# Moving the experts' first bias and maximum from VectorE to ScalarE, with one multiply for both halves

### What is the reference?

```python
logits = jnp.einsum('bsh,he->bse', x, gate_w) + gate_b
topk_vals, topk_idx = jax.lax.top_k(logits, K)
topk_weights = jax.nn.softmax(topk_vals, axis=-1)
mask = jax.nn.one_hot(topk_idx, E, dtype=topk_weights.dtype)
weights = jnp.einsum('bske,bsk->bse', mask, topk_weights)
h = jax.nn.relu(jnp.einsum('bsh,ehf->bsef', x, w1) + b1)
expert_out = jnp.einsum('bsef,efh->bseh', h, w2) + b2
return jnp.einsum('bseh,bse->bsh', expert_out, weights)
```

### What was edited?

ScalarE gets a new task, `relu_hidden`: it reads a bank, adds the bias and takes the maximum with zero, one instruction for each half, and writes the buffer `scaled`. VectorE then multiplies both halves in that buffer, in place, by the shares, in one instruction. ScalarE's rounding keeps its place in the chain and becomes a plain copy, and VectorE's low part becomes a subtraction without the maximum. The banks are given back to TensorE by ScalarE. TensorE's program is the same but for that wait.

```diff
-            def scale_hidden(n, e, f):
+            def scale_hidden(n, e):
 
                 x = NE * n + e
-                if f == 0:
-                    if e == 0:
-                        dve.wait_ge(spread_in[n], 16)
-                    if x >= 3:
-                        dve.wait_ge(sm["x_lo"], x - 2)
-                dve.wait_ge(sm["x_up"], 2 * x + f + 1)
-                dve.scalar_tensor_tensor(out=scaled[x % 3][:, f, :], in0=hidden_bank[f][:, 0:S],
-                                         scalar=C.eb1[:, e, f:f + 1], in1=spread[n % 2][:, e, :],
-                                         op0=ALU.add, op1=ALU.mult).then_inc(sm["x_scaled"], 1)
+                if e == 0:
+                    dve.wait_ge(spread_in[n], 16)
+                dve.wait_ge(sm["x_relued"], 2 * x + 2)
+                dve.tensor_tensor(scaled[x % 3][:, :, :], scaled[x % 3][:, :, :],
+                                  spread[n % 2][:, e:e + 1, :].broadcast_to([128, 2, S]), ALU.mult).then_inc(sm["x_scaled"], 1)
...
-                dve.scalar_tensor_tensor(out=mid[x % 3][1][:, :, :], in0=scaled[x % 3][:, :, :], scalar=0.0,
-                                         in1=mid[x % 3][0][:, :, :].bitcast(F32), op0=ALU.max, op1=ALU.subtract)\
-                   .then_inc(sm["x_lo"], 1)
+                dve.tensor_tensor(mid[x % 3][1][:, :, :], scaled[x % 3][:, :, :], mid[x % 3][0][:, :, :].bitcast(F32),
+                                  ALU.subtract).then_inc(sm["x_lo"], 1)
...
+            def relu_hidden(n, e, f):
+
+                x = NE * n + e
+                act.wait_ge(sm["x_up"], 2 * x + f + 1)
+                if f == 0 and x >= 3:
+                    act.wait_ge(sm["x_lo"], x - 2)
+                act.activation(scaled[x % 3][:, f, :], hidden_bank[f][:, 0:S], ACT.Relu,
+                               bias=C.eb1[:, e, f:f + 1]).then_inc(sm["x_relued"], 1)
+
             def high_parts(n, e):
-                act.wait_ge(sm["x_scaled"], U * n + 2 * e + 2)
+                act.wait_ge(sm["x_scaled"], NE * n + e + 1)
                 if NE * n + e >= 3:
                     act.wait_ge(sm["x_down"], NE * n + e - 2)
-                act.activation(mid[(NE * n + e) % 3][0][:, :, :], scaled[(NE * n + e) % 3][:, :, :], ACT.Relu).then_inc(sm["x_hi"], 1)
+                act.activation(mid[(NE * n + e) % 3][0][:, :, :], scaled[(NE * n + e) % 3][:, :, :], ACT.Copy).then_inc(sm["x_hi"], 1)
...
             for s in STEPS:
                 stage(s - 4, J.hidden, 0)
+                stage(s - 7, relu_hidden, 7, 0)
+                stage(s - 7, relu_hidden, 7, 1)
                 stage(s - 7, high_parts, 6)
                 stage(s - 5, expert_rows)
+                stage(s - 6, relu_hidden, 0, 0)
+                stage(s - 6, relu_hidden, 0, 1)
                 stage(s - 4, J.hidden, 1)
                 key_stage(s - 3, J.scale_output)
                 stage(s - 7, high_parts, 7)
                 key_stage(s - 2, J.turned_rows)
                 stage(s - 5, second_over_first)
+                stage(s - 6, relu_hidden, 1, 0)
+                stage(s - 6, relu_hidden, 1, 1)
                 stage(s - 4, J.hidden, 2)
                 stage(s - 4, J.hidden, 3)
                 stage(s - 6, high_parts, 0)
+                stage(s - 6, relu_hidden, 2, 0)
+                stage(s - 6, relu_hidden, 2, 1)
                 stage(s - 6, high_parts, 1)
...
             def first_layer(n, e, f):
...
                 if u >= 2:
-                    pe.wait_ge(sm["x_scaled"], u - 1)
+                    pe.wait_ge(sm["x_relued"], u - 1)
```

### What does the profiler show before the change?

The page is one execution under the profiler, slowest core; times in us unless marked ns, Lnnn a source line. Parts: engine busy times, 40 slices in busy tenths (PEclk is TensorE's granted clock), DMA queues, the critical chain, the costliest instruction groups (busy, mean ns, idle before and its releaser), DMA issues. The chain is left out here.

```text
span 411.1 us, 8702 instructions; the slowest of 8 cores (403.2 to 411.1 us)
## 1 busy us (share of the span) xinstructions
PE 333.6 (81%) x3007; PEld 278.4 (68%) x3007; DVE 266.0 (65%) x937; ACT 207.5 (50%) x429; POOL 113.5 (28%) x215
## 2 busy tenths in 40 slices
PE   0599968988889988899888797644588999998991
PEld 0599854866667766667666686433366789997990
DVE  7335445677667676677776675341237889999980
ACT  1145032777778777788777673423043354443430
POOL 5300021243444443444332315161234302010000
PEclk9999967799999899999999988956599999999996
DMA  4972423233322222212111100000000113031300
GB/s 74 154 122 75 147 67 89 76 119 98 104 77 87 91 77 86 63 53 55 44 47 52 62 2 1 2 1 0 1 2 0 51 61 112 2 111 36 103 16 14
DMA packets 32421, 25.02 MB, mean 61 GB/s; under 512 B 7146, under 2 KB 31059, under 8 KB 31865
## 3 DMA queue, kind: packets, MB, share of 16 engines
q1 hardware_dynamic: 31222, 23.78, 21.6%
q10 hardware_dynamic: 1155, 0.68, 0.9%
HBM read 14.01 MB, written 0.60 MB: 36 GB/s over the span
## 5 line engine op out<-in xcount | busy, mean ns | idle before, releaser
L664 DVE TENSOR_REDUCE att_negm<-bank 99x2 f32<-99x394 f32 x128 | 69.7, 565 | 23.0 <-PE bank L959 20.9
L839 ACT ACTIVATE att_E<-bank 99x396 f32<-99x396 f32 (+1 forms) x128 | 59.2, 503 | 21.8 <-PE bank L944 21.1
L944 PE MATMUL bank<-qst,kst 114*99 114x198 f32 (+1 forms) x256 | 51.8, 301 | 1.2 <-ACT att_E L839 0.8
L959 PE MATMUL bank<-kst,qst 112*99 112x198 f32 x256 | 49.7, 287 | 1.3 <-DVE att_negm L664 0.8
L944 PEld LDWEIGHTS bank<-qst,kst 114*99 114x99 f32 (+1 forms) x256 | 35.7, 181 | 11.7 <-issue 5.0
L959 PEld LDWEIGHTS bank<-kst,qst 112*99 112x99 f32 x256 | 35.1, 173 | 7.6 <-issue 4.1
L576 POOL TENSOR_TENSOR att_ve<-att_mv,eps 99x2 f32<-99x2 f32 x16 | 3.1, 197 | 95.8 <-DVE att_mv L678 95.8
L979 PE MATMUL bank<-att_E,vblk 98*32 98x198 f32 (+1 forms) x512 | 28.8, 343 | 0.9 <-ACT att_E L839 0.9
L979 PE MATMUL bank<-att_E,oblk 98*32 98x198 f32 (+1 forms) x512 | 28.5, 340 | 0.0
L350 PE MATMUL bank<-emb_w,emb_img 112*98 112x128 f32 x128 | 24.3, 357 | 4.7 <-ACT emb_img L191 4.7
L350 PEld LDWEIGHTS bank<-emb_w,emb_img 112*98 112x98 f32 x128 | 23.2, 267 | 4.8 <-issue 4.8
(11 more groups left out here) (220 smaller groups left out, 828.4 us busy)
## 6 DMA issues: line engine op xcount, KB each, us to landing
qst<-att_parts SPq DMA_DIRECT2D x96, 49.5 KB, 2.3
kst<-att_parts SPq DMA_DIRECT2D x96, 49.5 KB, 2.3
tail_spread<-weights_dram SPq DMA_DIRECT2D x4, 1096.0 KB, 5.6
emb_img<-in_x_dram SPq DMA_DIRECT2D x12, 196.0 KB, 8.9
tail_ew<-in_L_ffn_w_dram SPq DMA_DIRECT2D x16, 128.0 KB, 2.3
layers_fc<-in_L_tok_fc_w_dram SPq DMA_DIRECT2D x1, 512.0 KB
layers_fc<-in_L_tok_fc_w_dram SPq DMA_DIRECT2D x2, 256.0 KB
tail_w<-in_L_attn_w_dram SPq DMA_DIRECT2D x2, 256.0 KB
```

Of the source, the lines that this page charges most:

```text
L664: dve.tensor_reduce(negm[p][:, c_, g::PAIRS], src, AX.X, ALU.max, negate=True).then_inc(maxed, 1)
L839: act.activation(E[c_][0:nk, g, :, :], score_bank[u % 2][0:nk, 0:2 * NTP].rearrange("p (j t) -> p j t", j=2), ACT.Exp, scale=HD ** -0.5).t ...
L944: mm = pe.matmul(score_bank[u % 2][0:nk, j * NTP:(j + 1) * NTP], kst[q4][j][0:GUARD + 2, g, c_ * CP:c_ * CP + nk], qst[q4][0:GUARD + 2, g, :],
L959: mm = pe.matmul(max_bank[u % 2][0:CP, j * NTP:(j + 1) * NTP], qst[q4][0:GUARD, g, c_ * CP:(c_ + 1) * CP], kst[q4][j][0:GUARD, g, :], star ...
```

### What were the times without the change?

| what | value |
|---|---|
| median of 3 runs | 411.73 us |
| profiled execution: time, span of its slowest core | 412.95 us, 411.1 us |
| TensorE matmul busy, of the span | 333.6 us (81%) |
| VectorE busy | 266.0 us (65%) |
| ScalarE busy | 207.5 us (50%) |
| GpSimd busy | 113.5 us (28%) |
| spans of the eight cores | 403.2 to 411.1 us |
| expert work in the span, roughly | 330 to 402 us |

### Did it help?

The edit cost 2.8% of the run time.

The changed kernel takes 423.82 us (median of 4 runs, 422.34 to 425.38); the kernel before, 412.22 us (4 runs). The ratio is 1.0277, with a 95% interval of 1.0234 to 1.0319: slower by about 11.6 us. The forecast had the sign, but 413.0 us and a range that ends at 417.0.

What follows compares the result with a forecast made beforehand. The prediction took TensorE to set the pace where the change acts, with VectorE level. It summed -1 (TensorE gaps closed) + 1 (MLP tasks) + 0.7 (end) + 0.6 (full ScalarE) = +1.3 us: 413.0 us, within 409.4 to 417.0.

Steps and rivals of the forecast that it cites:

- the sign: Whole kernel: +1.3 us, so slower; chances 0.16 for faster, 0.46 for the same, 0.38 for slower.
- TensorE sets the pace: Expert stretch, 380 to 390 us: TensorE busy 10.00 of 10 us, VectorE 9.61; an expert costs TensorE 1.54 us.
- VectorE would be relieved: VectorE, each of 32 experts: two 497 ns instructions replaced by one of 719 ns, about 0.28 us less, 9 us in all.
- little of it would come to the path: Expert stretch: TensorE is full, only its gaps of 2 us can be closed; 1 us saved.
- a full ScalarE: Expert stretch: ScalarE needs 1.63 us for an expert against TensorE's 1.54, almost no room beside the joint block; 0.6 us lost.
- relus ahead of MLP tasks: Two steps with joint MLP and experts together: TensorE waits for MLP tasks behind ScalarE's relus; 0.5 us each, 1 us.
- the sum: Whole kernel: -1 + 1 + 0.7 + 0.6 = +1.3 us.
- the end: Last expert's chain: a 719 ns multiply instead of 497 ns and a 485 ns relu ahead of it; 0.7 us more.
- two losses follow: List of two losses: relus ahead of MLP tasks, 1 us, and the last expert's longer chain at the end, 0.7 us.

### Why was the prediction wrong?

The main cause of the measured 11.6 us is the order of ScalarE's tasks, not the work that it took over. ScalarE carries out its program in order. In the changed kernel the relus of expert 2 stand ahead of the rounding of expert 1, and TensorE makes the matmuls that the second relu needs only after the 24 matmuls of the joint MLP. The rounding, ready by 335.2 us, began at 338.93, and VectorE's low part, the joint residual and TensorE behind them waited with it. With ScalarE's waits put into the old kernel and no work added, it took 1.0232 times its time; with the two waits of expert 2 alone, 1.0156 times; with 64 activations of 511 ns added and no waits, 0.9988 times; and the changed kernel with the relus of expert 2 moved behind the rounding of expert 1 took 1.0144 times in place of 1.0277. A part of the loss came by way of TensorE's clock, which fell after the waits: by estimate about 4.5 us on the slowest core. The Trainium skill, "Perfetto Trace Analysis", section "Tensor Engine Instruction (MATMUL, LD_WEIGHTS)", calls the queues of ScalarE, VectorE and GpSimd strict FIFO; the idle 2.69 us of ScalarE ahead of work that was ready agrees with it.

Point by point:

- That TensorE sets the pace, 12 matmuls and 1.54 us for an expert, with VectorE level with it: right. With only experts left, the changed kernel starts 81 matmuls in 10 us, as the old one started 80.
- That VectorE would be relieved by 0.28 us for an expert, 9 us in all, and that little of it would come to the path: the means gave 2 x 497 - 725 = 269 ns, but a pair of the old instructions overlapped and took 0.91 us together, so about 0.2 us were saved, and VectorE's busy time fell by 5.4 us (266.0 to 260.6). None of it was seen in the time.
- That a full ScalarE would cost 0.6 us: not found as a cost of the work. The same work without the waits, and with VectorE still giving back the banks, cost nothing measurable, with ScalarE busy 9.16 of 10 us. Where ScalarE gives back the banks, a full stretch can matter: with its relus moved behind the MLP's tasks, TensorE waited 1.9 us once for a bank at the end of 4 us in which ScalarE had no gap.
- That relus ahead of MLP tasks would cost 0.5 us in each of two steps: the mechanism was right and its size too small. TensorE waited 1.9 us before the MLP's fourth up product and 0.7 us before its down product, 2.6 us in the two steps. With the relus of experts 0 and 1 moved behind those tasks, on top of the move of expert 2's, these waits were gone and one of 1.9 us for a bank came in. From the 24 matmuls that end the MLP with experts under way for the first time to the last element's turning back, three cores then took 69.7 in place of 71.4 us, 1.7 us less against the 1 us of the sum; on the other five the clock fell in the 24 matmuls (4.4 in place of 2.8 us) and took it back, so that the time fell too little to be told (1.0144 to 1.0101).
- That the end would cost 0.7 us by the last expert's longer chain: near in size, in part by luck. The last stretch, from the third element's turning back to the fourth's, took 12.77 in place of 11.92 us, 0.85 us more. But the two misplaced waits of expert 2 make part of that: put alone into the old kernel, without a longer chain, they made the stretch 12.32 us. With the pair of expert 2 moved behind the rounding, the changed kernel took 12.40 us and the old kernel with the waits alone 11.93, so the longer chain and the added work account for about 0.5 us.
- The step that failed is the list, "two losses follow". It looked at what stood behind the relus only where TensorE directly waits for it, the MLP tasks, and left out the roundings, whose delay goes to VectorE's low part, from there to the joint residual and the scaling behind it, and so to TensorE's attention and banks. The prediction priced a relu at the 0.485 us that it takes; what it cost was the 2.7 us that it stood waiting for matmuls behind 24 others in TensorE's program, once in each of the two steps, with what followed.
- The sum also held no term for the clock. After the waits TensorE fell to its lower level: on the slowest core a granted clock of 0.83 from 350 to 360 us, about 1.5 us, and of 0.59 from 369 to 377 us, about 3.0 us, both estimates. All eight cores lay between 0.90 and 0.97 from 340 to 390 us, where the old kernel had 1.00 on all. With the relus of expert 2 moved behind the rounding, it was 1.00 on all eight again, and from the first element's turning back to the second's the slowest core took 17.43 in place of 22.00 us.

What stays open: the changed kernel with all three moves is still 1.0101 times the old one (1.0027 to 1.0174), and on the cores whose clock stayed up it took 69.7 us against 67.2 over the expert stretch. The trace shows TensorE waiting 1.9 us for a bank behind a full stretch of ScalarE, and the longer end. Against the old kernel with the same waits in the same order, the changed kernel with one pair moved took about 1.5 us more (71.4 to 71.5 against about 70.0); how much of that comes from the release of the banks by ScalarE and how much from the added pass was not measured apart. Nor is it shown why the same waits bring the clock down on some cores and not on others.

### What carries over to other kernels?

When a task moves to another engine, its wait moves with it, into the middle of another program. Price it by what the wait ends on, that is when the producing engine's own program comes to it, and by what ready work stands behind it; the busy share of the receiving engine says little about either. Two cheap probes tell the parts apart before anything is rewritten: the waits alone, and the work alone. Compare them core by core: where the clock falls on some cores only, the slowest core by itself can hide a gain or show one that isn't there. And follow a delayed task on through the programs of the engines that it feeds: the first wait that TensorE shows may be two engines away from the cause.

### What did the hardware show that was not expected?

- ScalarE took 29.6 us of added activations beside its own work, up to 9.16 us busy in 10, with a ratio of 0.9988 (0.9956 to 1.0019).
- A few waits of TensorE, the last of 1.97 us, were followed by a stretch at the lower clock where six matmuls took 1.37 in place of 0.77 us, so that the waits were paid for a second time. It also came in the old kernel with two waits added on ScalarE for each element: on the slowest core a granted clock of 0.83 from 360 to 370 us, with 46 matmuls started.
- The same waits did not bring the clock down on every core of one execution. In that kernel the stretch from the first element's turning back to the second's took 18.7 to 18.8 us on the three cores that stayed at 1.00 and 20.3 or 21.8 us on the other five.
